# Attention: eight of 32 tiles summed by DMAs in two pieces, and two copies moved from ScalarE to VectorE

### Which function is being tuned?

```python
# attention of the layer (8 heads, d = 32, 4096 positions)
qkv = jnp.einsum('oc,bcs->bos', w_qkv, xf).reshape(b, 3, heads, d, hw)
q, k, v = (jnp.swapaxes(qkv[:, i], -2, -1) for i in range(3))
attn = softmax(einsum('bhsd,bhtd->bhst', l2norm(q), l2norm(k)) * temperature)
out = einsum('bhst,bhtd->bhsd', attn, v)            # then w_proj

# the layer
x = x + attention(layernorm_over_channels(x))
t = to_tokens(x)
t = t + ffn(layernorm(t))     # 8 experts, top 2, SiLU-gated, hidden 682
x = from_tokens(t, x)
```

### Which lines change?

Eight tiles per half instead of six go to the DMAs. Each of these tiles, and the final sum, is carried in two pieces of two heads, each piece with a semaphore and a chain of its own; a piece waits for the exponentials of its own two heads. The copies `take` and `take_dens` move from ScalarE to VectorE, and stand before VectorE's add of the same tile. The later steps of a half's rest move by two tiles.

```diff
-    AT_TAKE, AT_TOTAL, AT_DENS, AT_DEN = 1, 8, 10, 11
-    AT_INVERT, AT_TURN, AT_NORM = 12, 15, 16
-    AT_PROJ, AT_X1, AT_STAT = (18, 20, 23, 25), (22, 27), 29
+    AT_TAKE, AT_TOTAL, AT_DENS, AT_DEN = 1, 8, 10, 13
+    AT_INVERT, AT_TURN, AT_NORM = 14, 17, 18
+    AT_PROJ, AT_X1, AT_STAT = (20, 22, 25, 27), (24, 29), 31
-    DMA_TILES = (5, 9, 13, 17, 22, 26)
+    DMA_TILES = (3, 7, 10, 14, 17, 20, 24, 27)
+    PIECES = 2
+    PH = HALF // PIECES
...
 # GpSimd, which issues the DMAs
-                        if k:
-                            g.wait_ge(dma_sum, 16 * (hf * ND + k))
-                        elif hf:
-                            g.wait_ge(whole, 16 * hf)
-                        g.wait_ge(expd, 2 * i + 2)
-                        if k:
-                            g.dma_start(flat(dsums[:]), flat(Pb[i % NP]), accum_op=ALU.add).then_inc(dma_sum, 16)
-                        else:
-                            g.dma_start(dsums[:], Pb[i % NP]).then_inc(dma_sum, 16)
+                        for a in range(PIECES):
+                            part = slice(a * PH, (a + 1) * PH)
+                            if k:
+                                g.wait_ge(dma_sum[a], 16 * (hf * ND + k))
+                            elif hf:
+                                g.wait_ge(whole, 16 * PIECES * hf)
+                            g.wait_ge(expd, 2 * i + a + 1)
+                            if k:
+                                g.dma_start(flat(dsums[:, part]), flat(Pb[i % NP][:, part]), accum_op=ALU.add).then_inc(dma_sum[a], 16)
+                            else:
+                                g.dma_start(flat(dsums[:, part]), flat(Pb[i % NP][:, part])).then_inc(dma_sum[a], 16)
                     if hf < LAST:
-                        g.wait_ge(dma_sum, 16 * ND * (hf + 1))
                         g.wait_ge(v_sum, VH * (hf + 1))
-                        g.dma_start(flat(sums[:, hf % 2]), flat(dsums[:]), accum_op=ALU.add).then_inc(whole, 16)
+                        for a in range(PIECES):
+                            part = slice(a * PH, (a + 1) * PH)
+                            g.wait_ge(dma_sum[a], 16 * ND * (hf + 1))
+                            g.dma_start(flat(sums[:, hf % 2, part]), flat(dsums[:, part]), accum_op=ALU.add).then_inc(whole, 16)
...
 # ScalarE
-                        if (i - NP) % NT in DMA_TILES: s.wait_ge(dma_sum, 16 * carried(i - NP))
+                        if (i - NP) % NT in DMA_TILES: (the same wait, for each of the two dma_sum[a])
-                    if hf and t == AT_TAKE:
-                        take(hf - 1)
-                    if hf and t == AT_DENS:
-                        take_dens(hf - 1)
...
 # VectorE, ahead of the add of tile t
+                def take(hf):
+                    v.wait_ge(pv_done, (hf + 1) * NT)
+                    ...
+                    v.tensor_copy(att, ps[:, bank(hf % 2)]).then_inc(att_copied, 1)
+                def take_dens(hf):
+                    v.wait_ge(totalled, hf + 1)
+                    ...
+                    v.tensor_copy(dens, ps[:, bank(hf % 2)]).then_inc(dens_copied, 1)
...
+                    if hf and t == AT_TAKE:
+                        take(hf - 1)
+                    if hf and t == AT_DENS:
+                        take_dens(hf - 1)
```

More of the change, by code:

```diff
@@ L482, in phase_b @@
         dumped = [sem(f"dumped{i}", c) for i in range(3)]
-        x_in, x1_out, scored, expd, pv_done, v_sum, dma_sum, whole, totalled, dens_copied, den_ps, den_rec, att_copied, att_t, att_ready, proj_ps, x1_ready, stat = [
-            sem(n, c) for n in ("xr_in", "x1_out", "scored", "expd", "pv_done", "v_sum", "dma_sum", "whole", "totalled", "dens_copied", "den_ps", "den_rec", "att_copied",
+        dma_sum = [sem(f"dma_sum{a}", c) for a in range(PIECES)]
+        x_in, x1_out, scored, expd, pv_done, v_sum, whole, totalled, dens_copied, den_ps, den_rec, att_copied, att_t, att_ready, proj_ps, x1_ready, stat = [
+            sem(n, c) for n in ("xr_in", "x1_out", "scored", "expd", "pv_done", "v_sum", "whole", "totalled", "dens_copied", "den_ps", "den_rec", "att_copied",
                                 "att_t", "att_ready", "proj_ps", "x1_ready", "stat")]
@@ L537, in _ @@
                         i = hf * NT + t
-                        if k:
-                            g.wait_ge(dma_sum, 16 * (hf * ND + k))
-                        elif hf:
-                            g.wait_ge(whole, 16 * hf)
-                        g.wait_ge(expd, 2 * i + 2)
-                        if k:
-                            g.dma_start(flat(dsums[:]), flat(Pb[i % NP]), accum_op=ALU.add).then_inc(dma_sum, 16)
-                        else:
-                            g.dma_start(dsums[:], Pb[i % NP]).then_inc(dma_sum, 16)
+                        for a in range(PIECES):
[9 more added lines that the diff above has]
+                                g.dma_start(flat(dsums[:, part]), flat(Pb[i % NP][:, part])).then_inc(dma_sum[a], 16)
                     if hf < LAST:
-                        g.wait_ge(dma_sum, 16 * ND * (hf + 1))
                         g.wait_ge(v_sum, VH * (hf + 1))
-                        g.dma_start(flat(sums[:, hf % 2]), flat(dsums[:]), accum_op=ALU.add).then_inc(whole, 16)
-                g.wait_ge(dma_sum, 16 * HALFS * ND)
+                        for a in range(PIECES):
+                            part = slice(a * PH, (a + 1) * PH)
+                            g.wait_ge(dma_sum[a], 16 * ND * (hf + 1))
+                            g.dma_start(flat(sums[:, hf % 2, part]), flat(dsums[:, part]), accum_op=ALU.add).then_inc(whole, 16)
+                for a in range(PIECES):
+                    g.wait_ge(dma_sum[a], 16 * HALFS * ND)
             @block.tensor
@@ L593, in total @@
                     if hf < LAST:
-                        pe.wait_ge(whole, 16 * (hf + 1))
+                        pe.wait_ge(whole, 16 * PIECES * (hf + 1))
                     else:
-                        pe.wait_ge(dma_sum, 16 * ND * HALFS)
+                        for a in range(PIECES):
+                            pe.wait_ge(dma_sum[a], 16 * ND * HALFS)
                         for j in range(HALF):
@@ L664, in _ @@
             def _(s):
[L665 to L677, removed]
                 def x1_copy(n, h):
                     s.wait_ge(proj_ps, TW * n + 2 * h + 2)
+                    if h == 0 and n == 0:
+                        s.wait_ge(dumped[2], 16)
                     if h == 0 and n:
@@ L692, in _ @@
                         if (i - NP) % NT in DMA_TILES:
-                            s.wait_ge(dma_sum, 16 * carried(i - NP))
+                            for a in range(PIECES):
+                                s.wait_ge(dma_sum[a], 16 * carried(i - NP))
                         else:
@@ L705, in _ @@
                         s.activation(Pb[i % NP][:, 2 * a:2 * a + 2], ps[:, at:at + 2], ACT.Exp).then_inc(expd, 1)
-                    if hf and t == AT_TAKE:
-                        take(hf - 1)
-                    if hf and t == AT_DENS:
-                        take_dens(hf - 1)
                     if hf and hf % 2 == 0 and t in AT_X1:
                         x1_copy(hf // 2 - 1, AT_X1.index(t))
-                take(LAST)
-                take_dens(LAST)
                 x1_copy(NW - 1, 0)
@@ L749, in scale_weights @@
                     chain(v.tensor_tensor(scales[:, 4:5], scales[:, 4:5], tot[:, 2:3], ALU.mult))
+                def take(hf):
+                    v.wait_ge(pv_done, (hf + 1) * NT)
+                    if hf:
+                        v.wait_ge(att_t, hf)
+                    else:
+                        v.wait_ge(dumped[2], 16)
+                    v.tensor_copy(att, ps[:, bank(hf % 2)]).then_inc(att_copied, 1)
+                def take_dens(hf):
+                    v.wait_ge(totalled, hf + 1)
+                    if hf:
+                        v.wait_ge(den_ps, hf)
+                    v.tensor_copy(dens, ps[:, bank(hf % 2)]).then_inc(dens_copied, 1)
                 def invert(hf):
@@ L788, in _ @@
                         v.tensor_tensor(sums[:, hf % 2], sums[:, hf % 2], Pb[i % NP], ALU.add).then_inc(v_sum, 1)
+                take(LAST)
+                take_dens(LAST)
                 invert(LAST)
```

### What does the profiler show before the change?

How to read it: one execution, slowest core, us unless ns; L and a number is a source line. 1 busy time by engine, 2 the same in 40 slices (tenths; PEclk the granted TensorE clock), 3 DMA queues, 4 the chain that set the end, 5 groups by cost and what they waited for, 6 DMA issues and landing times. The chain is left out here.

```text
span 1873.4 us, 43703 instructions
## 1 busy us (share of the span) xinstructions
PE 1714.0 (91%) x17326; PEld 856.8 (46%) x17327; DVE 1423.2 (76%) x1547; ACT 1263.9 (67%) x1617; POOL 258.2 (14%) x313
## 2 busy tenths in 40 slices
PE   7995999999999999999999999673599999999994
PEld 3542333433333334334333343372467667766762
DVE  4765999899899998998998989648844455555456
ACT  4764999999999999999999999442322222222222
POOL 2110000011001000000000010000023322223320
PEclk9997999999999999999999999855599999999995
DMA  4563755665655656565656556394001111111118
GB/s 149 181 193 98 201 131 129 134 134 128 145 121 127 148 131 130 128 139 128 137 122 144 122 131 141 75 385 136 9 32 39 42 39 42 39 39 39 39 39 272
DMA packets 83266, 221.77 MB, mean 118 GB/s; under 512 B 11566, under 2 KB 50046, under 8 KB 68658
## 3 DMA queue, kind: packets, MB, share of 16 engines
q0 software_dynamic: 26688, 151.91, 34.7%
q1 hardware_dynamic: 56434, 67.78, 11.3%
HBM read 70.50 MB, written 25.56 MB: 51 GB/s over the span
## 5 line engine op out<-in xcount | busy, mean ns | idle before, releaser
L705 ACT ACTIVATE Pb<-ps 128x1024 f32<-128x1024 f32 x732 | 706.5, 1219 | 39.5 <-PE ps L572 37.7
L788 DVE TENSOR_TENSOR sums<-sums,Pb 128x2048 f32<-128x2048 f32 x276 | 632.5, 2292 | 48.6 <-ACT Pb L705 23.4
L572 PE MATMUL ps<-Q,K 98*32 98x512 f16 x8192 | 573.5, 382 | 24.7 <-PEq L141 18.5
L572 PEld LDWEIGHTS ps<-Q,K 98*32 98x32 f16 x8192 | 186.9, 95 | 515.2 <-issue 234.0
L588 PE MATMUL ps<-Pb,V 128*32 128x512 f32 x2928 | 379.1, 594 | 0.0
L705 ACT ACTIVATE late<-ps 128x1024 f32<-128x1024 f32 x292 | 293.6, 1218 | 9.8 <-PE ps L572 9.0
L1216 ACT ACTIVATE hT<-ps 128x512 f16<-128x512 f32 (+1 forms) x142 | 61.9, 488 | 341.6 <-PE ps L1168 341.6
L1161 PE MATMUL ps<-WX,xt 128*128 x1704 | 273.0, 309 | 11.2 <-issue 9.3
L788 DVE TENSOR_TENSOR sums<-sums,late 128x2048 f32<-128x2048 f32 x108 | 247.5, 2292 | 19.8 <-ACT late L705 9.9
L1244 DVE TENSOR_TENSOR hT<-ps,hT 128x512 f16<-128x512 f32 (+1 forms) x142 | 72.6, 553 | 192.9 <-ACT hT L1216 192.9
L1161 PEld LDWEIGHTS ps<-WX,xt 128*128 128x128 f16 x1704 | 147.4, 97 | 132.5 <-issue 31.8
(11 more groups left out here) (212 smaller groups left out, 1392.0 us busy)
## 6 DMA issues: line engine op xcount, KB each, us to landing
dsums<-Pb POOLq DMA_DIRECT2D x67, 1024.0 KB, 7.3
dsums<-late POOLq DMA_DIRECT2D x29, 1024.0 KB, 7.5
sums<-dsums POOLq DMA_DIRECT2D x15, 1024.0 KB, 7.2
wst<-in_w POOLq DMA_DIRECT2D x16, 682.0 KB, 6.1
WX<-in_w SPq DMA_DIRECT2D x16, 682.0 KB, 11.7
Y<-expert_out SPq DMA_DIRECT2D x16, 512.0 KB, 8.8
K<-kl SPq DMA_DIRECT2D x96, 64.0 KB, 2.0
Q<-q_dram SPq DMA_DIRECT2D x168, 32.0 KB, 1.8
```

The source lines that it names most:

```text
L572: m = pe.matmul(ps[r * D:(r + 1) * D, score_banks(h) + b], K8[0:KR, f * HALF + j, t * P + r * D:t * P + (r + 1) * D], Q8[0:KR, f, j, :], s ...
L705: s.activation(Pb[i % NP][:, 2 * a:2 * a + 2], ps[:, at:at + 2], ACT.Exp).then_inc(expd, 1)
L788: v.tensor_tensor(sums[:, hf % 2], sums[:, hf % 2], Pb[i % NP], ALU.add).then_inc(v_sum, 1)
```

### How fast was the old version?

| | |
|---|---|
| time, median of 3 runs | 1876.37 us (1874.86 to 1877.92) |
| the profiled execution: own time, span of its trace | 1875.47 us, 1873.4 us |
| TensorE matmul busy | 1714.0 us (91%) |
| VectorE busy | 1423.2 us (76%) |
| ScalarE busy | 1263.9 us (67%) |
| from 300 to 1100 us: busy TensorE, VectorE, ScalarE | 794.6, 744.4, 770.4 us |
| from 300 to 1100 us: granted TensorE clock, DMA share | 1.00, 0.59 |

### Did it help?

Run time stayed within half a per cent, down by 0.4%.

The kernel after takes 1866.88 us (median of 12 runs, 1863.15 to 1873.98) against 1874.84 us before (12 runs, 1872.70 to 1877.92): 8.0 us less, a ratio of 0.996 with a 95% interval of 0.9949 to 0.9972. The profiled execution of after took 1870.23 us, 3.4 us over its median, so its trace shows a little less gain than the times do.

A forecast was written before the change was run, and what follows sets the result against it. TensorE and ScalarE's exponentials set the pace in turn, about 63 us per half; two copies off ScalarE save 0.48 us plus half of that, about 0.75 us per half, 12 us over 16 halves: 1864 us, range 1850 to 1877.

The forecast's parts named there:

- The value copy's 0.48 us per half: ScalarE-bound stretch of each half: the value copy delays the next exponential by 0.48 us, all of it coming back.
- The denominator copy, counted half: After the totals, where TensorE is slower: this copy should cost the same 0.48 us, but only half is counted.
- The sum over 16 halves: Whole attention: both copies off ScalarE save about 0.75 us per half, 12 us over 16 halves.
- several tiles ahead of their users: VectorE's line: the two moved copies of 512 columns sit several tiles before the work that uses them.
- Nine DMA steps fit in a half: DMA chain: nine steps per half, not seven, at 6 us each with issue, take 54 us of 63.
- the way to slower that the forecast named: DMA chain: pieces do not overlap, nine steps need over 65 us; 3 us per half gives 1925 us; slower, chance 0.12.
- ScalarE should seldom wait for a sum: ScalarE's buffers: one comes round after seven tiles, 13 us, so waits for DMA sums should be rare.
- the part that does not shrink: DMA step: of 7.3 us to landing, about 2.8 us is not transfer and stays for half a tile.
- VectorE's slack: VectorE per half: it gives up two adds of 2048 columns for two copies of 512, so gains slack.

### Why the forecast of 1864 us was near, and which of its terms were off

The forecast was 1864 us, 12.4 us less than the 1876.37 us known then; measured were 1866.88 us against 1874.84 us, 8.0 us less. That the time came within 2.9 us, though the gain fell 4.4 us short, is in part luck: the kernel before, measured again, was 1.5 us faster than in the three runs from which the forecast started.

**Main cause.** The gain is the two copies that left ScalarE: that of the finished value product and that of the softmax denominators, both out of PSUM. With these moved to VectorE (and the later steps of a half's rest placed as in the change), and no change to the DMAs, the kernel took 1867.79 us; with the DMA part and the later steps kept and the copies put back on ScalarE it took 1874.23 us, a ratio to before of 0.9994 (0.9985 to 1.0002). In part of each half TensorE waits for ScalarE's exponentials, so what is taken off ScalarE there comes off the half: from 300 to 1100 us those waits fell from 5.3 us in 13 to 0.3 us in one, and a pair of halves from 126.25 to 124.86 us.

**The value copy's 0.48 us per half, all of it gained: right.** It was read from the start of the copy to the start of the next exponential. With this copy alone put back a pair of halves grew from 124.86 to 125.81 us, 0.48 us per half. The Trainium skill ("ScalarE: Activation LUTs", section "What ACT_TABLE_LOAD costs") gives 186 ns plus 0.833 ns per column for an instruction with immediate scale and bias, of which about 93 ns overlap with the next one; by that a copy of 512 columns is an estimated 0.52 us. The trace agrees within 0.04 us.

**The denominator copy, counted half: mis-sized.** The forecast gave it 0.24 us per half, because it follows the totals, where TensorE is the slower engine. Put back alone it cost 0.16 us (125.17 us for a pair, one run), a third of its step and not a half. The reason is argued, not shown: some 10 us behind such a copy (520.59 us) ScalarE does wait 0.34 us for TensorE's scores (530.80), but where the other two thirds went was not followed.

**The sum over 16 halves: one half too many, and one term left out.** The copies stand in the pace of 15 halves only, as those of the last half come behind the loop: 0.64 us times 15 is 9.6 us, not 12. And the copies' new place costs some of it in the tail. The forecast had them "several tiles ahead of their users", which holds in the loop and fails behind it. There VectorE still has adds, and the value copy, for which TensorE's totals wait, now stands behind these: the denominator copy that follows the totals came 8.3 us after the last exponential, against 5.2 us with the same DMAs and the copies on ScalarE, and 5.2 us also with the value copy alone put back. About half of these 3.1 us is, by an estimate, TensorE's clock: behind 3.51 us of idling the totals took 1.94 and 1.81 us at a granted clock of 0.54, against 1.07 and 1.06 us at 1.00. This part varies, as with the first half's DMA tiles later the same order took 7.3 us. So 9.6 less 3.1 leaves 6.5 us, near the 7.35 us between the two medians (1874.23 and 1866.88).

**Nine DMA steps fit in a half: right, though not free.** The forecast put half a tile at 5 us to landing and 6 us with its issue; the median to landing was 5.4, and from 511.55 to 553.85 us the chain of the second pieces made seven steps of 6.04 us, some of which waited for exponentials and not for a DMA. With the eight tiles in one piece the kernel took 1985.59 us (one run) and ScalarE waited 81 us of 800 for sums; so the way to slower that the forecast named is real, and the split is what avoids it. "ScalarE should seldom wait for a sum" held: four waits, 4.3 us in the profiled execution. The Trainium skill ("DMA: Bandwidth & Descriptors", section "Anatomy of one DMA — SWDGE (gpsimd) path") puts the fixed part of a DMA issued by GpSimd at about 2.0 us. From 7.3 us for a tile and 5.4 for half of one the part that does not shrink is an estimated 3.5 us here, where the forecast had 2.8; with a second piece in flight these traces cannot part fixed cost from queueing.

**VectorE's slack and two more tiles by DMA: no gain clear of noise here.** The forecast counted no time for them, rightly. With six tiles left by DMA VectorE was busy 766.6 of 800 us and a pair of halves still took 124.83 us. With the copies on ScalarE, the eight tiles brought the denominator copy to 5.2 us after the last exponential instead of 7.5; against that the first half took 60.9 us instead of 59.7, and ScalarE waited 1.9 us for DMA sums.

**Open.** The first half grew from 59.7 to 63.1 us in the profiled execution, with a 2.25 us wait for the first DMA sum; from 205 to 212 us TensorE was busy only 4.7 us, and its granted clock was 0.77. With that half's DMA tiles later the wait was gone, but the time was 1868.20 us, no lower. Copying only the last half's value product on ScalarE was not tried, nor moving the copies without the later steps.

### What carries over to other kernels?

Where two engines set the pace in turn, an instruction taken off one of them is worth its start-to-start step only in the stretches where that engine is awaited; elsewhere it returns a part, here a third. Price it place by place, then look at the tail by itself, since an engine that has slack in the loop may be the last to finish there. And let a steady period that repeats to 0.03 us in one trace (here a pair of halves without a long wait for a sum) part effects that the spread of the whole times hides.

### What was not expected of the hardware?

The kernel after varies more: 1863.2 to 1874.0 us, against 1872.7 to 1877.9 before. Its DMA engines are busier (a share of 0.80 to 0.83 from 300 to 1100 us, 0.59 before), but with the same DMAs and both copies on ScalarE 11 runs lay between 1872.4 and 1878.4 us, and the copies alone, with a share of 0.60, ran from 1865.6 to 1871.4 us in only four runs; so what spreads the times is not settled. A copy of 128x512 floats out of PSUM has a row of 0.76 to 1.00 us on ScalarE between exponentials, but pushes the next exponential back by only 0.48 us, since neighbours overlap; on VectorE its row is 0.68 us.
